# Spreading the attention epilogue over a head's steps and taking the FFN weight quantisation out of the attention loop

## The chip, the cores and the metric

One Trainium2 chip, 8 cores, one batch element of the input on each. All cores run the same program on their own data and exchange nothing. The metric is the device time, in microseconds (us), of the slowest core.

## The reference

```python
x = layernorm(x + attention(x))       # 8 x 2048 x 1024, 16 heads of 64, rotary q and k, softmax
x = layernorm(x + ffn(x))

def ffn(x, weight, bias):             # weight 1024 x 1024
    x_mat = quantize_e4m3(x2d, 1.0).astype(float16)
    w_mat = quantize_e4m3(weight, 1.0).astype(float16)
    return (x_mat @ w_mat.T).astype(float32) + bias
```

Both the activations and the weight of the FFN are rounded to the 8-bit e4m3 grid before the product.

## The kernel before

One core handles 2048 rows of 1024. The program is a list of operations, each with an engine and with tokens it waits for (`Sched.add`, called `A`, and `Sched.dma`, called `DM`). The list is replayed engine by engine: **each engine runs its operations strictly in the order in which they were put on the list**, and a wait blocks everything behind it on the same engine.

It has three stages.

1. Projections, to about 316 us: the input is transposed, q, k and v are computed, and the rotary step is applied.
2. Attention, to about 997 us: 32 steps of the loop over `heads` (four blocks of 512 queries by eight pairs of heads; one such step is called a head here). In a head, `kt` runs over 16 key tiles. `emit_scores` (L384, two matmuls on TensorE into `ps_sc`), `emit_pv` of the tile two before (L412, two matmuls into `ps1`, which has two halves, `pset` 0 and 1, used in turn) and `emit_exp` (L397, one activation of 128x1024 on ScalarE into `PT`) are put on the list in this order. Scores of tile `kt` wait for the exponential of `kt - 2`; an exponential waits for its scores and for the product that read its `PT` slot. The last two products of a head are put on the list in the next head.
   - `emit_post`, called at `kt == 5` of the next head, closes a head: VectorE copies its sums from `ps1` to `oa_sb` (L427), TensorE transposes them back in eight 65x128 pieces (L434), and VectorE takes eight reciprocals (L446) and adds eight scaled pieces to `xf` (L458).
   - `emit_wf_chain(cc)`, called at `kt == 9` of every odd head until eight are done, so in heads 1, 3 to 15, quantises one of eight tiles of the FFN weight, 128x1024. GpSimd issues its load into the single buffer `wfs` (L349) once the chain before has written its result. Then ScalarE takes Abs (L318) and Ln (L320), VectorE two operations (L323, L326), ScalarE Exp (L329), VectorE four operations (L332, L335, L338, L340), of which the last writes `wfq[:, cc, :]`. Each step waits for the one before.
3. Layer norm and FFN, to the end: 16 row tiles go through nine stages in a software pipeline (`stage_fn`), one round for each new tile, the later stages first in a round. The first stage waits for `attn_done`, the last addition to `xf`.

Between 2 and 3 stand these lines (L503 to L506):

```python
    while len(wf_toks) < NC:
        emit_wf_chain(len(wf_toks))
    while post_q:
        emit_post(*post_q.pop(0))
```

Before the change, the first loop finds `len(wf_toks) == NC` (8) and puts nothing on the list; the second closes the last head.

Of the kernel before, what the change touches and what calls it, by code (L numbers as in the profile page):

```python
# [13 lines left out]
NC = D // 128  # L14
# [59 lines left out]
def build_nc():  # L74
# [26 lines left out]
    def sb(name, shape, dt=F32, side="left"):  # L101
        cm = nc.sbuf_tensor(name, list(shape), dt, side=side)
        t = cm.__enter__()
        live_cms.append(cm)
        return t, cm
# [315 lines left out]

        return emit_scores, emit_exp, emit_pv, (hA, hB)

    def emit_post(hA, hB, qc, last_pv, pset):
        base = pset * 1024
        def eva(e, base=base):
            return e.tensor_copy(oa_sb[0:65, :], ps1[0:65, base:base + 1024])  # L427
        t_ev = A("V", eva, waits=[last_pv, trp_done[0], trp_done[1]])
        last_trp = None
        for half in range(2):  # L430
            for t in range(4):
                col0 = base + half * 512 + t * 65
                def trf2(e, half=half, t=t, col0=col0):
                    return e.transpose(ps1[:, col0:col0 + 65],  # L434
                                       oa_sb[0:65, half * 512 + t * 128: half * 512 + (t + 1) * 128],
                                       eye32[0:65, 0:65])
                last_trp = A("T", trf2,
                             waits=[t_ev, t_eye] if (half == 0 and t == 0) else [],
                             inc=(half == 1 and t == 3))
        trp_done[pset] = last_trp  # L440
        last_rc = None
        for j in range(8):
            half, t = j // 4, j % 4
            col0 = base + half * 512 + t * 65
            def rcf(e, j=j, col0=col0):
                return e.reciprocal(rc_sb[:, j:j + 1], ps1[:, col0 + 64:col0 + 65])  # L446
            last_rc = A("V", rcf,
                        waits=[last_trp, prev_div_ref[0]] if j == 0 else [],
                        inc=(j == 7))
        last_div = None  # L450
        for j in range(8):
            half, t = j // 4, j % 4
            h = hA if half == 0 else hB
            col0 = base + half * 512 + t * 65
            qtile = qc * 4 + t
            def dvf(e, h=h, j=j, col0=col0, qtile=qtile):
                xsl = xf[:, qtile, h * 64:(h + 1) * 64]
                return e.scalar_tensor_tensor(  # L458
                    xsl, ps1[:, col0:col0 + 64], rc_sb[:, j:j + 1],
                    xsl, ALU.mult, ALU.add)  # L460
            last_div = A("V", dvf, waits=[last_rc, t_xf] if j == 0 else [],
                         inc=(j == 7))
        div_done[pset] = last_div
        prev_div_ref[0] = last_div
        return t_ev

    heads = [(qc, hp) for qc in range(4) for hp in range(8)]
    post_q = []
# [3 lines left out]
    for idx, (qc, hp) in enumerate(heads):  # L472
        emit_scores, emit_exp, emit_pv, (hA, hB) = attention_head(qc, hp, idx == 0)
        pset = idx % 2
        carry = prev_exp
        sc_tok = emit_scores(0, carry)
        if pending_pv is not None:
            p_emit, e14, e15, p_set, p_args = pending_pv
            p_emit(NT - 2, e14, p_set)
        emit_exp(0, sc_tok)  # L480
        sc_tok = emit_scores(1, carry)
        if pending_pv is not None:
            last_pv_prev = p_emit(NT - 1, e15, p_set)
            post_q.append(p_args + (last_pv_prev, p_set))
            pending_pv = None
        emit_exp(1, sc_tok)
        for kt in range(2, NT):
            sc_tok = emit_scores(kt, carry)
            emit_pv(kt - 2, exp_hist[kt - 2], pset)
            emit_exp(kt, sc_tok)  # L490
            if kt == 5 and post_q:
                emit_post(*post_q.pop(0))
            if kt == 9 and (idx % 2 == 1) and len(wf_toks) < NC:
                emit_wf_chain(len(wf_toks))
        pending_pv = (emit_pv, exp_hist[NT - 2], exp_hist[NT - 1], pset,
                      (hA, hB, qc))
        prev_exp = exp_hist[NT - 1]
        exp_hist = {}
# [6 lines left out]
    while post_q:  # L505
        emit_post(*post_q.pop(0))  # L506
    attn_done = prev_div_ref[0]
    t_wfq = wf_toks[-1]
    attn_done = prev_div_ref[0]
    t_wfq = wf_toks[-1]  # L510

    free(oa_cm); free(PT_cm)
    free(va_cm); free(kT_cm); free(qT_cm)
# [5 lines left out]
    zf, zf_cm = sb("zf", (128, 4, 1024))  # L519
    bf_s, bf_cm = sb("bf_s", (128, D))  # L520
    qs2, qs2_cm = sb("qs2", (128, 3, 1024))
    yf, yf_cm = sb("yf", (128, 6, 1024))
    bar3 = sched.barrier_tokens()
    t_bf = DM("SY", lambda e: e.dma_start(out=bf_s[:], in_=bf_h), waits=bar3)
# [36 lines left out]
    def stage_fn(stg, st):  # L561
# [2 lines left out]
        c0 = (st % 4) * 4  # L564
        c2_ = 16 + par * 4
        if stg == 0:
            deps = [attn_done, t_wfq, rot_use["st1"].get(st % 4)]
            tk["sum"] = A("V", lambda e: e.reduce_sum(stat[:, c0:c0 + 1], xf[:, st, :],
                                                      axis=mybir.AxisListType.X),
                          waits=deps)  # L570
            tk["sq"] = A("S", lambda e: e.activation(wfs[:], xf[:, st, :], AF.Square,
                                                     bias=0.0, scale=1.0,
                                                     accum_out=stat[:, c0 + 1:c0 + 2]),
                         waits=deps + [rot_use["dump"][0]])
# [83 lines left out]
            rot_use["psb4"][par] = tk["tqe"]  # L658
        elif stg == 6:
            poff = par * 1024  # L660
            mm_waits = [tk["tqe"], t_wfq, rot_use["ffn"].get(par)]
            last = None
            for cc in range(NC):
                for c2 in range(2):
                    def mf(e, cc=cc, c2=c2, st=st, poff=poff):
                        return e.matmul(ps1[:, poff + c2 * 512: poff + (c2 + 1) * 512],  # L666
                                        yqT[:, cc, st * 128:(st + 1) * 128],
                                        wfq[:, cc, c2 * 512:(c2 + 1) * 512],
                                        start=(cc == 0), stop=(cc == NC - 1))
                    last = A("T", mf, waits=mm_waits if (cc == 0 and c2 == 0) else [],  # L670
                             inc=(cc == NC - 1 and c2 == 1))
            zs = st % 4
            tk["z1"] = A("V", lambda e, zs=zs, poff=poff: e.tensor_add(  # L673
# [7 lines left out]
        elif stg == 7:  # L681
            zs = st % 4
            deps = [tk["z2"], rot_use["st2"].get(par)]
            tk["sum2"] = A("V", lambda e, zs=zs: e.reduce_sum(
                stat[:, c2_:c2_ + 1], zf[:, zs, :], axis=mybir.AxisListType.X),
                waits=deps)
            tk["sq2"] = A("S", lambda e, zs=zs: e.activation(
                wfs[:], zf[:, zs, :], AF.Square, bias=0.0, scale=1.0,
                accum_out=stat[:, c2_ + 1:c2_ + 2]),
                waits=deps + [rot_use["dump"][0]])  # L690
            rot_use["dump"][0] = tk["sq2"]
            tk["mean2"] = A("V", lambda e: e.tensor_scalar_mul(
                stat[:, c2_ + 2:c2_ + 3], stat[:, c2_:c2_ + 1], 1.0 / D),
                waits=[tk["sum2"]])
            tk["msq2"] = A("V", lambda e: e.tensor_mul(
                stat[:, c2_ + 3:c2_ + 4], stat[:, c2_ + 2:c2_ + 3],
                stat[:, c2_ + 2:c2_ + 3]), waits=[tk["mean2"]])
            tk["var2"] = A("V", lambda e: e.scalar_tensor_tensor(
                stat[:, c2_:c2_ + 1], stat[:, c2_ + 1:c2_ + 2], 1.0 / D,
                stat[:, c2_ + 3:c2_ + 4], ALU.mult, ALU.subtract),  # L700
                waits=[tk["sq2"], tk["msq2"]])
            tk["ln2"] = A("S", lambda e: e.activation(
                stat[:, c2_ + 1:c2_ + 2], stat[:, c2_:c2_ + 1], AF.Ln,
                bias=consts[:, C_EPS:C_EPS + 1], scale=1.0), waits=[tk["var2"], t_k])
            tk["rstd2"] = A("S", lambda e: e.activation(
                stat[:, c2_:c2_ + 1], stat[:, c2_ + 1:c2_ + 2], AF.Exp,
                bias=0.0, scale=-0.5), waits=[tk["ln2"]])
        elif stg == 8:
            zs = st % 4
            tk["o"] = A("V", lambda e, zs=zs: e.tensor_scalar(  # L710
                xf[:, st, :], zf[:, zs, :], stat[:, c2_ + 2:c2_ + 3],
                stat[:, c2_:c2_ + 1], ALU.subtract, ALU.mult), waits=[tk["rstd2"]])
            rot_use["zf"][zs] = tk["o"]
            rot_use["st2"][par] = tk["o"]
            def stf(e, st=st):
                return e.dma_start(out=out_h[st * 128:(st + 1) * 128, :],
                                   in_=xf[:, st, :])
            out_toks.append(DM("SY", stf, waits=[tk["o"]], close=(st == NT - 1)))

    NSTG = 9  # L720
    for r in range(NT + NSTG - 1):
        for stg in reversed(range(NSTG)):
            st = r - stg
            if 0 <= st < NT:
                stage_fn(stg, st)
# [96 lines left out]
```

How the kernel before makes its waits and increments, by code:

```python
    def replay(self, eng_name, engine, sems):  # L58
        names = {"G": ("G", "GC")}.get(eng_name, (eng_name,))
        lastw = {}
        for eng, fn, waits, inc in self.items:
            if eng not in names:
                continue
            for we, wv in waits:
                if lastw.get(we, -1) >= wv:
                    continue
                engine.wait_ge(sems[we], wv)
                lastw[we] = wv
            inst = fn(engine)
            if inc:
                inst.then_inc(sems[eng], 16 if eng in self.DMA else 1)
```

## Time and profile before

| | |
|---|---|
| median of 3 runs | 1241.54 us (1240.52 to 1241.55) |
| the profiled execution's own time | 1243.42 us |
| its span on the slowest core, from first to last instruction | 1241.9 us (cores: 1236.5 to 1241.9 us) |
| TensorE matmul busy | 808.3 us (65%) |
| VectorE (DVE) busy | 537.3 us (43%) |
| ScalarE (ACT) busy | 687.3 us (55%) |
| GpSimd (POOL) busy | 127.6 us (10%) |
| mean granted TensorE clock | 0.88 of full speed |

The span lies 1.5 us below the time of the same execution. The busy shares are averages over three stages with different limits, so they have to be read stage by stage. A granted clock of 1.0 is 2.4 GHz and 0.5 is 1.2 GHz; a value between is a mean over time at the two levels. In the rows, PE is TensorE, PEld its weight loads, SP the sync engine.

### The profile page before, as it was taken

To read this page: it belongs to the slowest core of one execution; us is meant where nothing else is said; L and a number is where in the kernel's file an instruction comes from. 1 tells how busy PE (TensorE), PEld (TensorE's weight loads), DVE (VectorE), ACT (ScalarE), POOL (GpSimd) and SP (SyncE) were. 2 spreads that over 40 slices of the span, in tenths; PEclk is the share of its full clock that TensorE was granted. 3 is DMA by queue.
4 is the path that set the end of the run, shared out by engine and by line. 5 is a ranking of instruction groups with operands and counts; after the bars stand their busy time and mean duration, and the time that the engine had idled before them with its cause. 6 is when DMAs were issued, how large, how long until landed. Compare 5 with 4: busy or idle time off the path is not lost.

```text
span 1241.9 us, 11558 instructions; the slowest of 8 cores (1236.5 to 1241.9 us)
## 1 busy us (share of the span) xinstructions
PE 808.3 (65%) x3584; PEld 284.2 (23%) x3584; DVE 537.3 (43%) x974; ACT 687.3 (55%) x729; POOL 127.6 (10%) x66
## 2 busy tenths in 40 slices
PE   0396765679776766766876878787787815343354
PEld 0342322224222222211211222222222202111121
DVE  4358758753132132132222212112121178888887
ACT  0000000000678888888887888888888864555533
POOL 0045647540000000000000000000000000000000
PEclk9998887789989988988988999999999967766767
DMA  9842151310710000000000000000000000010002
GB/s 132 126 68 60 43 102 34 68 35 1 241 64 1 18 18 1 18 17 5 13 18 1 1 1 1 1 1 1 1 1 1 1 17 1 34 49 36 34 34 85
DMA packets 15131, 42.79 MB, mean 34 GB/s; under 512 B 2144, under 2 KB 2272, under 8 KB 15072
## 3 DMA queue, kind: packets, MB, share of 16 engines
q0 software_dynamic: 6624, 15.73, 7.3%
q1 hardware_dynamic: 8448, 26.33, 7.0%
q8 instruction: 30, 0.49, 0.2%
q14 instruction: 29, 0.24, 0.1%
HBM read 36.81 MB, written 8.39 MB: 36 GB/s over the span
## 4 chain that ended last, share of the span: by engine, by line
PE 33%; ACT 25%; DVE 14%; issue 9%; POOL 7%; DMA 7%; SPq 3%; ACTq 0%; DVEq 0%; POOLq 0%
ACT PT L397 19%; PE ps L412 16%; PE ps_sc L384 11%; PE ps L283 4%; DMA srep_s<-srep 3%; POOL rs L248 2%; POOL rs L246 2%; POOL ro L249 2%; DMA wb<-wqT 1%; SPq L261 1%; DVE zf L673 1%; DMA qT<-ro 1%; PE ps L434 1%; DVE zf L678 1%; PE ps L219 1%
## 5 line engine op out<-in xcount | busy, mean ns | idle before, releaser
L397 ACT ACTIVATE PT<-ps_sc,k_s 128x1024 bf16<-128x1024 f32 x512 | 545.2, 1110 | 93.5 <-PE ps L412 90.6
L412 PE MATMUL ps<-PT,va 128*65 128x512 bf16 x1024 | 332.9, 408 | 0.8 <-ACT PT L397 0.8
L384 PE MATMUL ps_sc<-qT,kT 64*128 64x512 bf16 x1024 | 209.5, 398 | 167.6 <-ACT PT L397 155.5
L427 DVE COPY oa_sb<-ps 65x1024 f32<-65x1024 f32 x32 | 39.1, 1221 | 346.1 <-PE ps L412 346.1
L397 ACT ACT_TABLE_LOAD x1 | 1.3, 1283 | 316.1 <-PE ps_sc L384 316.1
L666 PE MATMUL ps<-wfq,yqT 128*128 128x512 bf16 x256 | 89.2, 524 | 116.6 <-ACT yqT L656 116.6
L219 PE MATMUL ps<-xT,wb 128*128 128x512 bf16 x512 | 124.4, 409 | 58.2 <-DVE qraw L230 50.5
L384 PEld LDWEIGHTS ps_sc<-qT,kT 64*128 64x128 bf16 x1024 | 61.7, 93 | 396.9 <-issue 394.8
L412 PEld LDWEIGHTS ps<-PT,va 128*65 128x65 bf16 x1024 | 73.7, 112 | 125.7 <-issue 125.7
L219 PEld LDWEIGHTS ps<-xT,wb 128*128 128x128 bf16 x512 | 52.8, 104 | 129.5 <-issue 78.1
L446 DVE RECIPROCAL rc_sb<-ps 128x1 f32<-128x1 f32 x256 | 20.1, 151 | 127.2 <-PE ps L434 113.8
L283 PE MATMUL ps<-wb,xT 128*128 128x512 bf16 x256 | 60.0, 399 | 16.2 <-DVE va L293 9.2
L666 PEld LDWEIGHTS ps<-wfq,yqT 128*128 128x128 bf16 x256 | 31.1, 126 | 169.7 <-issue 161.4
L458 DVE SCALAR_TENSOR_TENSOR xf<-ps,rc_sb,xf 128x64 f32<-128x64 f32 x256 | 52.0, 275 | 4.8 <-DMA xf<-x 1.6
L246 POOL TENSOR_TENSOR rs<-qraw,srep_s 128x1024 bf16<-128x1024 bf16 x16 | 39.6, 2473 | 79.2 <-DMA qT<-ro 39.0
L349 POOL DMA_DIRECT2D wfs<-wfT x8 | 4.3, 541 | 365.9 <-DVE wfq L340 314.3
L243 DVE TENSOR_TENSOR rs<-qraw,srep_s 128x1024 bf16<-128x1024 bf16 x16 | 41.7, 2605 | 0.0
L248 POOL TENSOR_TENSOR rs<-qraw,crep_s 128x1024 bf16<-128x1024 bf16 x16 | 41.0, 2561 | 0.0
L177 PE MATMUL psb<-eyebf_s,xb 128*128 128x128 bf16 x128 | 10.4, 254 | 44.7 <-DMA srep_s<-srep 43.6
L244 DVE TENSOR_TENSOR ro<-rs 128x1024 bf16<-128x1024 bf16 x16 | 38.7, 2420 | 1.7
L241 DVE TENSOR_TENSOR rs<-qraw,crep_s 128x1024 bf16<-128x1024 bf16 x16 | 26.5, 1656 | 29.4 <-DMA qT<-ro 20.2
L249 POOL TENSOR_TENSOR ro<-rs 128x1024 bf16<-128x1024 bf16 x16 | 38.1, 2381 | 2.3
(74 smaller groups left out, 583.5 us busy)
## 6 DMA issues: line engine op xcount, KB each, us to landing
xf<-x SPq DMA_DIRECT2D x1, 8192.0 KB, 30.8
out<-xf SPq DMA_DIRECT2D x16, 512.0 KB, 2.6
xb<-x POOLq DMA_DIRECT2D x1, 4096.0 KB, 35.4
qT<-ro SPq DMA_DIRECT2D x32, 128.0 KB, 2.4
kT<-ro SPq DMA_DIRECT2D x32, 128.0 KB, 2.4
wfs<-wfT POOLq DMA_DIRECT2D x8, 512.0 KB, 3.6
wb<-wqT POOLq DMA_DIRECT2D x1, 2048.0 KB, 18.6
wb<-wkT POOLq DMA_DIRECT2D x1, 2048.0 KB, 17.3
```

Of the source, the lines that this page charges most:

```text
L219: return e.matmul(ps[:, nq * 512:(nq + 1) * 512], wb[:, pi, cc, dt * 128:(dt + 1) * 128], xT[:, cc, nq * 512:(nq + 1) * 512], start=(cc == ...
L243: t2 = A("V", lambda e, sl=sl: e.tensor_mul(rs[:, 1, :], qraw[:, 1, sl], srep[:, sl]))
L246: g1 = A("GC", lambda e, sl=sl: e.tensor_mul(rs[:, 2, :], qraw[:, 0, sl], srep[:, sl]), waits=rope_deps if hh == 0 else [g_done])
L248: g2 = A("GC", lambda e, sl=sl: e.tensor_mul(rs[:, 3, :], qraw[:, 1, sl], crep[:, sl]))
L249: g_done = A("GC", lambda e, sl=sl: e.tensor_add(ro[:, 1, sl], rs[:, 2, :], rs[:, 3, :]), waits=[g1, g2])
L283: return e.matmul(ps[:, nv * 512:(nv + 1) * 512], xT[:, cc, st * 128:(st + 1) * 128], wb[:, 0, cc, nv * 512:(nv + 1) * 512], start=(cc == ...
L384: return e.matmul(ps_sc[:, slot, half * 512:(half + 1) * 512], kT[r0:r0 + 64, hp, kt * 128:(kt + 1) * 128], qT[r0:r0 + 64, hp, q0:q0 + 512 ...
L397: return e.activation(PT[:, slot, :], ps_sc[:, slot, :], AF.Exp, bias=consts[:, C_SHIFT:C_SHIFT + 1], scale=0.125)
L412: return e.matmul(ps1[0:65, base:base + 512], va[:, kt, h * 65: h * 65 + 65], PT[:, slot, half * 512:(half + 1) * 512], start=(kt == 0), s ...
L427: return e.tensor_copy(oa_sb[0:65, :], ps1[0:65, base:base + 1024])
L458: return e.scalar_tensor_tensor(xsl, ps1[:, col0:col0 + 64], rc_sb[:, j:j + 1], xsl, ALU.mult, ALU.add)
L666: return e.matmul(ps1[:, poff + c2 * 512: poff + (c2 + 1) * 512], yqT[:, cc, st * 128:(st + 1) * 128], wfq[:, cc, c2 * 512:(c2 + 1) * 512] ...
```

## The change

`emit_post` is cut in three. In the loop over heads, the copy to `oa_sb` goes on the list at `kt == 4`, one transpose at each `kt` from 5 to 12, and the reciprocals and additions at `kt == 13`. The call of `emit_wf_chain` in the loop over heads is removed, and a call is added at the top of the rounds of stage 3. The FFN matmuls wait for one tile of the weight at a time instead of for the last. The squares of the two layer norms, of which only the sum is used, go to a buffer of their own, `dump_t`, instead of `wfs`. The four lines quoted above (L503 to L506) are not in the diff: they stay.

```diff
-    def emit_post(hA, hB, qc, last_pv, pset):
+    def post_evac(hA, hB, qc, last_pv, pset):
         base = pset * 1024
         def eva(e, base=base):
             return e.tensor_copy(oa_sb[0:65, :], ps1[0:65, base:base + 1024])
         t_ev = A("V", eva, waits=[last_pv, trp_done[0], trp_done[1]])
...
+        return (hA, hB, qc, pset, t_ev)
+
+    def post_transpose(state, j, last):
+        hA, hB, qc, pset, t_ev = state
+        base = pset * 1024
+        half, t = j // 4, j % 4
+        col0 = base + half * 512 + t * 65
+        def trf2(e, half=half, t=t, col0=col0):
+            return e.transpose(ps1[:, col0:col0 + 65],
+                               oa_sb[0:65, half * 512 + t * 128: half * 512 + (t + 1) * 128],
+                               eye32[0:65, 0:65])
+        return A("T", trf2, waits=[t_ev, t_eye] if j == 0 else [], inc=(j == 7))
+
+    def post_finish(state, last_trp):
+        hA, hB, qc, pset, t_ev = state
+        base = pset * 1024
         trp_done[pset] = last_trp
...
         div_done[pset] = last_div
         prev_div_ref[0] = last_div
-        return t_ev
+
+    def emit_post(hA, hB, qc, last_pv, pset):
+        state = post_evac(hA, hB, qc, last_pv, pset)
+        last = None
+        for j in range(8):
+            last = post_transpose(state, j, last)
+        post_finish(state, last)
...
+        post_state = [None, None]
         for kt in range(2, NT):
             sc_tok = emit_scores(kt, carry)
             emit_pv(kt - 2, exp_hist[kt - 2], pset)
             emit_exp(kt, sc_tok)
-            if kt == 5 and post_q:
-                emit_post(*post_q.pop(0))
-            if kt == 9 and (idx % 2 == 1) and len(wf_toks) < NC:
-                emit_wf_chain(len(wf_toks))
+            if kt == 4 and post_q:
+                post_state[0] = post_evac(*post_q.pop(0))
+            if post_state[0] is not None and 5 <= kt <= 12:
+                post_state[1] = post_transpose(post_state[0], kt - 5, post_state[1])
+            if kt == 13 and post_state[0] is not None:
+                post_finish(post_state[0], post_state[1])
+                post_state = [None, None]
...
-            deps = [attn_done, t_wfq, rot_use["st1"].get(st % 4)]
+            deps = [attn_done, rot_use["st1"].get(st % 4)]
...
-            tk["sq"] = A("S", lambda e: e.activation(wfs[:], xf[:, st, :], AF.Square,
+            tk["sq"] = A("S", lambda e: e.activation(dump_t[:], xf[:, st, :], AF.Square,
...
-            mm_waits = [tk["tqe"], t_wfq, rot_use["ffn"].get(par)]
+            mm_waits = [tk["tqe"], rot_use["ffn"].get(par)]
             last = None
             for cc in range(NC):
+                mm_waits_cc = [wf_toks[cc]] + (mm_waits if cc == 0 else [])
...
-                    last = A("T", mf, waits=mm_waits if (cc == 0 and c2 == 0) else [],
+                    last = A("T", mf, waits=mm_waits_cc if c2 == 0 else [],
...
     for r in range(NT + NSTG - 1):
+        if r < NC and len(wf_toks) < NC:
+            emit_wf_chain(len(wf_toks))
         for stg in reversed(range(NSTG)):
```

## Rows read from the trace of the kernel before

**Rows 1.** The page: busy tenths and granted clock in 40 equal slices.

```profile
DVE  4358758753132132132222212112121178888887
ACT  0000000000678888888887888888888864555533
PEclk9998887789989988988988999999999967766767
```

**Rows 2.** Busy time by stretch (us busy, instructions), granted clock, stage 3.

```profile
997.00:1241.90 244.90, 98.66 (x394) 40.26 (x394) 199.76 (x305) 115.64 (x192) 0.00 (x0) 0.70 0.09 37
```

**Rows 3.** Timeline of VectorE: the copies that close a head (start, us).

```profile
338.89 1.22 DVE L427 COPY oa_sb<-ps 65x1024 f32<-65x1024 f32 x1 [23.66 <-PE ps L412]
...
704.17 1.22 DVE L427 COPY oa_sb<-ps 65x1024 f32<-65x1024 f32 x1 [11.89 <-PE ps L412]
...
763.91 1.22 DVE L427 COPY oa_sb<-ps 65x1024 f32<-65x1024 f32 x1 [11.82 <-PE ps L412]
...
861.29 1.22 DVE L427 COPY oa_sb<-ps 65x1024 f32<-65x1024 f32 x1 [11.83 <-PE ps L412]
...
979.59 1.22 DVE L427 COPY oa_sb<-ps 65x1024 f32<-65x1024 f32 x1 [11.82 <-PE ps L412]
```

**Rows 4.** Timeline of all engines: the first weight chain.

```profile
349.30 1.05 ACT L318 ACTIVATE qsc<-wfs 128x1024 f32<-128x1024 f32 x1
...
351.69 0.75 DVE L323 TENSOR_SCALAR qsc<-qsc,k_s 128x1024 f32<-128x1024 f32 x1 [3.74 <-ACT qsc L320]
...
353.46 1.15 ACT L329 ACTIVATE qsc<-qsc,k_s 128x1024 f32<-128x1024 f32 x1 [1.88 <-DVE qsc L326]
...
354.71 0.75 DVE L332 TENSOR_SCALAR qsc<-qsc,cder 128x1024 f32<-128x1024 f32 x1 [1.35 <-ACT qsc L329]
...
358.31 0.69 DVE L340 TENSOR_SCALAR wfq<-qsc 128x1024 bf16<-128x1024 f32 x1
...
359.64 0.54 POOL L349 DMA_DIRECT2D wfs<-wfT  x1 [43.03 <-DVE wfq L340]
```

**Rows 5.** Landing times of the eight weight loads, from their line's view.

```profile
DMA to landing us min/median/max: 3.4/3.6/9.9
```

**Rows 6.** The chain that ended last, in stage 1: a landing and its reader.

```profile
100.90 2.31 DMA qT<-ro
103.35 2.63 POOL rs L246
```

**Rows 7.** The chain that ended last, from attention to stage 3.

```profile
995.89 1.11 ACT PT L397
...
997.84 1.23 DVE oa_sb L427
...
1002.52 1.23 DVE stat L568
```

**Rows 8.** Timeline of all engines: the transposes of one head, then a steady stretch.

```profile
806.58 2.12 ACT L397 ACTIVATE PT<-ps_sc,k_s 128x1024 bf16<-128x1024 f32 x2 [0.18 <-PE ps L412]
...
807.32 0.66 PE L434 MATMUL ps<-eye_s,oa_sb 65*128 65x65 f32 x8
...
808.95 2.12 ACT L397 ACTIVATE PT<-ps_sc,k_s 128x1024 bf16<-128x1024 f32 x2 [0.25 <-PE ps L412]
...
812.51 0.39 PE L384 MATMUL ps_sc<-qT,kT 64*128 64x512 bf16 x2 [0.35 <-ACT PT L397]
...
812.83 0.62 PE L412 MATMUL ps<-PT,va 128*65 128x512 bf16 x2
...
813.51 0.39 PE L384 MATMUL ps_sc<-qT,kT 64*128 64x512 bf16 x2
```

**Rows 9.** Groups by line: the transposes of all heads (busy, mean ns of one).

```profile
L434 PE MATMUL ps<-eye_s,oa_sb 65*128 65x65 f32 x256 | 21.1, 225 | 1.5 <-DVE oa_sb L427 1.5
```

**Rows 10.** Timeline of TensorE behind the first weight chain.

```profile
355.75 0.61 PE L384 MATMUL ps_sc<-qT,kT 64*128 64x512 bf16 x2 [5.26 <-ACT PT L397]
...
357.29 0.61 PE L384 MATMUL ps_sc<-qT,kT 64*128 64x512 bf16 x2
```

More of the change, by code:

```diff
@@ L428, in emit_post @@
         t_ev = A("V", eva, waits=[last_pv, trp_done[0], trp_done[1]])
[L429 to L439, printed above, removed]
+        return (hA, hB, qc, pset, t_ev)
[12 more added lines that the diff above has]
+        base = pset * 1024
         trp_done[pset] = last_trp
@@ L507, in build_nc @@
     attn_done = prev_div_ref[0]
-    t_wfq = wf_toks[-1]
     attn_done = prev_div_ref[0]
-    t_wfq = wf_toks[-1]
     free(oa_cm); free(PT_cm)
@@ L521, in build_nc @@
     qs2, qs2_cm = sb("qs2", (128, 3, 1024))
+    dump_t, _dump_cm = sb("dump_t", (128, 1024))
     yf, yf_cm = sb("yf", (128, 6, 1024))
@@ L687, in stage_fn @@
             tk["sq2"] = A("S", lambda e, zs=zs: e.activation(
-                wfs[:], zf[:, zs, :], AF.Square, bias=0.0, scale=1.0,
+                dump_t[:], zf[:, zs, :], AF.Square, bias=0.0, scale=1.0,
                 accum_out=stat[:, c2_ + 1:c2_ + 2]),
```

## The prediction

> **What bounds the kernel now.** I read the spans of the cores first: they lie within 0.4% of each other, so one core stands for all. Then the slices of the page [rows 1]: ScalarE is busy to eight or nine tenths through attention while VectorE idles at one to three; in stage 3 the two change places, with VectorE at eight tenths. The stretch table of stage 3 [rows 2] says the same in us: VectorE 199.76 of 244.90, TensorE 98.66. So in attention a delay of ScalarE costs time and VectorE is free; in stage 3 time on VectorE costs, and in between, where one chain of single steps runs alone, everything costs. Third, the timeline of VectorE, filtered to the copy that closes a head, gives the length of each head without adding anything up [rows 3]. Fourth, the timeline through one weight chain [rows 4], and last the chain of waits across the border between the stages [rows 7].
>
> **Where the weight chains go.** This decides the case, and it is read in the code. The diff removes the call in the heads and adds one in the rounds of stage 3. But the loop `while len(wf_toks) < NC` at L503 to L504 stays. With the call in the heads gone it finds no chain on the list and puts all eight there, one after another, behind the last exponential and ahead of the closing of the last head. The new call then finds eight and does nothing. The chains therefore leave a stage where they cost part of their length and stand in a place where nothing else runs: TensorE has finished its products, and the first operation of stage 3 waits for `attn_done`, which follows the closing of the last head, which is queued on VectorE behind the last chain.
>
> **Step 1, what the heads gain.** The copy of head 0's sums starts at 338.89, that of head 16's at 704.17: 365.28 us for 16 heads, eight with a chain [rows 3]. Without chains, 979.59 - 704.17 = 275.42 us for 14 heads, 19.67 each, or 314.8 for 16. Gain: 365.28 - 314.8 = 50.5 us. This counts the stop of ScalarE and the slow matmuls after it as well. The undisturbed heads from 763.91 to 861.29 take 97.38 / 5 = 19.48 us; the 14 hold 2.7 us more, which I let stand in the price, since the changed heads should look like these. At 19.48 the gain would be 365.28 - 311.6 = 53.7 us. Both ends are kept; I take 50.5.
>
> **Step 2, what a chain costs alone.** From the start of Abs at 349.30 to the end of the last VectorE step at 358.31 + 0.69 = 359.00 is 9.70 us [rows 4]. These steps already wait only for each other, so the same length holds outside attention. GpSimd issues the next load at 359.64, 0.64 us later. The load lands 3.6 us after its issue (median; 3.4 the least) [rows 5]. From a landing to the start of its reader: 100.90 + 2.31 = 103.21 to 103.35, 0.14 us [rows 6]. In the heads the load had more than a head to land, and nobody waited for it. Now the next chain can't start before it, because `wfs` is one buffer and its load waits for the chain before. The period is 9.70 + 0.64 + 3.6 + 0.14 = 14.08 us.
>
> The first load still goes out at the start of attention and is there. So the burst is 7 x 14.08 + 9.70 = 108.3 us. In it 8 x 9.70 = 77.6 us are work and 7 x 4.38 = 30.7 are the newly exposed loads. The longest landing, 9.9 us, is that of one load only; I keep it as an upper bound: 7 x 6.3 = 44 us more. The least, 3.4, takes 1.4 us off. I take the median, as nothing else moves data during the burst.
>
> The Trainium skill (DMA: Bandwidth & Descriptors, Anatomy of one DMA) gives a fixed 2.0 us plus bytes over 436 GB/s for a GpSimd load, 3.2 us for 512 KB. The trace has 3.6 instead. By the page the sum would be 7 x 0.4 = 2.8 us smaller; the row is used.
>
> **Step 3, where the burst lands.** The last exponential ends at 995.89 + 1.11 = 997.00; the copy of the last head starts at 997.84, after two more products [rows 7]. The burst starts right behind the exponential, so it ends at 997.0 + 0.1 + 108.3 = 1105.4, and the copy can follow at 1105.5 instead of 997.84: 107.6 us later, less what step 1 moved the whole forward. The 0.8 us of the products is covered by the burst. From the copy to the first sum of stage 3 it is 4.68 us as before (997.84 to 1002.52). What the burst makes late is everything on the list of every engine but TensorE's two last products; nothing of stage 3 can be done under it, as it all waits for `attn_done`.
>
> **Step 4, the spread transposes.** A pair of steady exponentials starts every 2.30 us; the pair over the eight transposes took 808.95 - 806.58 = 2.37 [rows 8]. The burst of transposes costs 0.07 us a head, 2.2 us in 31 heads, and that is all there is to gain. Eight of them took 0.66 us, 0.08 each. In a steady pair TensorE waits 0.35 us in one gap (before 812.51) and 812.83 + 0.62 to 813.51 = 0.06 in the other. One transpose fits the first; in the second it would push the scores by about 0.02. The next exponential there is started by ScalarE coming free, not by TensorE, as the exponentials run in joined pairs, so this should vanish. I take -2.2 us, and as upper bound 0.08 for each of the four in the tight gaps, 4 x 31 x 0.08 = +10 us.
>
> The closing itself (reciprocals and additions, 2.4 us of VectorE) moves from `kt` 5 to `kt` 13. The next user of that half of `ps1` is the product put on the list at `kt` 2 of the next head, five steps of 1.15 = 5.7 us later. VectorE has no other work now, so this wait isn't reached, by some 3 us. If a step of ScalarE stood in between, up to 3 us would be free. Cost nothing.
>
> **Step 5, the rest.** The separate `dump_t` and the waits by weight tile: nothing. Both tokens are long old when the burst is over, and the order of the squares among themselves stays. The load of the FFN bias starts behind the same barrier and is needed several rounds later. Stage 3 keeps its 244 us; TensorE comes to it after a longer idle time, but it starts that stage slow already (slices of 6 to 7 tenths [rows 1], mean 0.70 [rows 2]) and waits for the others there. Plus or minus 2 us.
>
> **Sum.** +107.6 - 50.5 - 2.2 = +54.9 us. The profiled execution has a span of 1241.9 us and a time of 1243.4, so the changed one should have a span near 1297 and a time near 1298. It lies 1.9 us above the median of the runs, 1241.54; against that median I predict 1296.5 us, 4.4% slower. Differences within 0.2% (2.5 us) can't be told from no change.
>
> **Rivals.**
>
> *A: the chains run in the rounds of stage 3 (other side).* The place is the top of rounds 0 to 7. Their loads would then be hidden by a round. A chain's VectorE work is 353.46 - 351.69 plus 359.00 - 354.71 = 6.06 us [rows 4], and with the waits for ScalarE up to 9.70. On a VectorE that bounds the stage that is 48 to 78 us for eight. With the gain of 52.7 from steps 1 and 4 the kernel ends at -5 to +25: 1237 to 1267 us. It decides at 6.6 us a chain: below that the change is faster. Against it: L503 stands outside the diff. Also, the FFN matmuls of tile 0 go on the list in round 6 and name the token of weight tile 7, which that plan creates in round 7; the list could not even be built. 3%, a third of it faster.
>
> *B: the clock takes back part of step 1.* After a chain, a pair of scores takes 0.61 us instead of 0.39 and steps are 357.29 - 355.75 = 1.54 us apart instead of 1.15 [rows 10, 8]. Of the 53.7 / 8 = 6.7 us that a chain costs its head, ScalarE's stop is 353.46 + 1.15 - 349.30 = 5.3 [rows 4]; the other 1.4 are this slow stretch. If the stretches did not come from the chains but were due about as often anyhow, the eight would stay, 11 us, and 1307.5 would be the time. For it: the first slices of attention show 8 or 9 tenths. Against: after the last chain they show 9 throughout [rows 1]. 7%.
>
> *C: a transpose alone is not as cheap as one of eight.* One has a mean of 225 ns from start to end [rows 9]. If alone it held TensorE for all of that, the tight gaps would each lose 0.225 - 0.06 = 0.165 us: 4 x 31 x 0.165 = 20.5 us, and the 2.2 of step 4 are not gained: +77.6, 1319 us. Against it: the eight ran in 0.66 us with the change from and to other matmuls included, and isolated pieces between other matmuls should pipeline in the same manner. 5%.
>
> The Trainium skill (TensorE: Matmul & The Clock Gate, Part 4: PE-mode transpose) gives about 390 ns for a 128x128 bf16 transpose in isolation and 275 in a kernel's context. By the 275 this rival would cost 4 x 31 x 0.215 = 27 us instead of 20.5. No row shows such a transpose alone.
>
> *D: the exposed loads are slower than the median*, all cores now asking at one moment with nothing between. At 1 to 2 us more each it is 7 to 14 us: 1303 to 1310. They were issued at nearly one moment before, too. Inside the range.
>
> **How the numbers follow.** Forecast 85%, A 3%, B 7%, C 5%. The forecast's bounds: low 1296.5 - 3.2 (clean heads) - 1.4 (landings) - 2 (stage 3) = 1290; high with half of the transposes' bound and 1 us more per load, 1296.5 + 6 + 7 = 1310. The range takes B in and on the low side allows as much again for a landing near the 2.3 us of [rows 6]: 1286 to 1313. Slower 96%, within 0.2% 2%, faster 2%, all but the first from A and what I may have misread in the list.
>
> **What the profile of the changed kernel would show.** Right: copies 19.5 to 19.7 us apart from the first head to the last but one; no L318 operation in attention; eight chains with starts 14.1 us apart, the first near 944 (997 - 52.7), the last done near 1053, with TensorE idle and its granted clock at half; VectorE waiting for ScalarE, and ScalarE for a landing of `wfs`; the copy of the last head about 55 us later than before; steady pairs of exponentials still 2.30 us apart over the transposes. Wrong: chains between operations of stage 3 (A), slow stretches every 45 us in the first half of attention (B), pairs of 2.4 us and more at `kt` 6 to 12 (C), a period above 15 us (D).

## The result

The changed kernel takes 1295.14 us (median of 8 runs, 1293.48 to 1297.09) against 1241.54 of the kernel before (8 runs, 1240.52 to 1243.7): a ratio of 1.043, 95% interval 1.0419 to 1.0442. It is 53.6 us slower, where 54.9 was forecast. The profiled execution has a time of 1294.22 and a span of 1292.7 us. Some executions of every kernel are longer, with a lower granted clock on the cores of one die; all ratios and intervals in this document leave these out, the medians of the experiments take them in.

The page of the changed kernel, busy tenths and granted clock in 40 slices of 32 us, against [rows 1]:

```profile
DVE  4367856842112112112112112112134468888887
ACT  0000000001988888888888888888832245445542
PEclk9997877889999999999999999999955556677678
```

Attention is shorter and at full clock from its start to its end; behind it, where ScalarE was at eight tenths and VectorE took over at once, stand four slices in which both are at two to six tenths and TensorE is granted half its clock. That is the burst. The stretch table shows it alone, and stage 3 behind it against [rows 2] (us; busy and instructions of TensorE, its loads, VectorE, ScalarE, GpSimd; clock, DMA):

```profile
316.00:944.00 628.00, 495.98 (x2292) 169.78 (x2292) 109.49 (x529) 547.05 (x516) 0.41 (x1) 1.00 0.05 15
944.00:1056.00 112.00, 1.10 (x8) 0.94 (x8) 49.13 (x70) 26.39 (x28) 3.70 (x7) 0.50 0.11 38
1056.00:1292.70 236.70, 96.18 (x384) 39.65 (x384) 192.72 (x281) 112.97 (x186) 0.00 (x0) 0.70 0.09 36
```

In the 112 us TensorE runs eight transposes, those that close the last head, and nothing else.

The timeline of VectorE, filtered to the copies, against [rows 3]; the third row is the one-before-last head's, and the fourth, from the chain of waits (start, us), the last head's, which stood at 997.84 before [rows 7]:

```profile
338.47 1.22 DVE L427 COPY oa_sb<-ps 65x1024 f32<-65x1024 f32 x1 [23.45 <-PE ps L412]
357.87 1.22 DVE L427 COPY oa_sb<-ps 65x1024 f32<-65x1024 f32 x1 [3.99 <-PE ps L412]
...
921.70 1.22 DVE L427 COPY oa_sb<-ps 65x1024 f32<-65x1024 f32 x1 [4.00 <-PE ps L412]
```

```profile
1047.02 1.23 DVE oa_sb L427
...
1052.06 1.23 DVE stat L582
```

30 heads take 921.70 - 338.47 = 583.2 us, 19.44 each; before they took 979.59 - 338.89 = 640.7. Attention has gained 57.5 us. The last copy is nevertheless 1047.02 - 997.84 = 49.2 us later, so the burst has cost about 107. The last interval says the same by itself: 1047.02 - 921.70 = 125.32 us now, 997.84 - 979.59 = 18.25 before.

Its second chain in the timeline of all engines, against [rows 4]:

```profile
949.28 0.54 POOL L349 DMA_DIRECT2D wfs<-wfT  x1 [632.87 <-DVE wfq L340]
953.12 1.06 ACT L318 ACTIVATE qsc<-wfs 128x1024 f32<-128x1024 f32 x1 [8.88 <-DMA wfs<-wfT]
...
955.52 0.75 DVE L323 TENSOR_SCALAR qsc<-qsc,k_s 128x1024 f32<-128x1024 f32 x1 [6.88 <-ACT qsc L320]
...
962.13 0.69 DVE L340 TENSOR_SCALAR wfq<-qsc 128x1024 bf16<-128x1024 f32 x1
963.44 0.53 POOL L349 DMA_DIRECT2D wfs<-wfT  x1 [13.62 <-DVE wfq L340]
967.07 1.06 ACT L318 ACTIVATE qsc<-wfs 128x1024 f32<-128x1024 f32 x1 [8.64 <-DMA wfs<-wfT]
```

From Abs to the end of the last step 962.82 - 953.12 = 9.70 us, then 0.62 to the issue, then 3.63 to the next Abs: 13.95. The view of L318 sums the waits for the loads, and gives its first and last start in the line above:

```profile
L318 ACT ACTIVATE qsc<-wfs x8: 1046/1056/1056, 938.9 to 1037.1; 128x1024 f32<-128x1024 f32 x8
  DMA wfs<-wfT: 61.0, 7
```

ScalarE waited seven times for a landing (the 61.0 us also hold the time in which the chain before was still on VectorE, when the load had not even been issued). (1037.1 - 938.9) / 7 = 14.03 us from chain to chain.

### The profile page after: what moved, and what is told of

Its sections match the earlier page's. It is cut to its first block, busy times and chain, and to the rows that moved or that the text cites. A ratio compares the mean times of both kernels' runs of the same rounds, so it can differ in the third digit from the quotient of the medians.

```text
span 1292.7 us, 11565 instructions; the slowest of 8 cores (1284.7 to 1292.7 us)
## 1 busy us (share of the span) xinstructions
PE 791.5 (61%) x3584; PEld 299.7 (23%) x3584; DVE 537.8 (42%) x974; ACT 686.5 (53%) x729; POOL 127.6 (10%) x66
## 4 chain that ended last, share of the span: by engine, by line
ACT 29%; PE 28%; DVE 16%; issue 9%; DMA 8%; POOL 7%; SPq 3%; ACTq 0%; DVEq 0%; POOLq 0%
ACT PT L397 22%; PE ps L412 13%; PE ps_sc L384 9%; PE ps L283 4%; DMA srep_s<-srep 3%; POOL rs L248 2%; POOL rs L246 2%; POOL ro L249 2%; DMA wfs<-wfT 2%; DVE zf L688 1%; DMA wb<-wqT 1%; SPq L261 1%; DMA qT<-ro 1%; DVE zf L693 1%; PE ps L219 1%
## 5 line engine op out<-in xcount | busy, mean ns | idle before, releaser
L412 PE MATMUL ps<-PT,va 128*65 128x512 bf16 x1024 | 318.8, 393 | 0.8 <-ACT PT L397 0.8
L384 PE MATMUL ps_sc<-qT,kT 64*128 64x512 bf16 x1024 | 201.3, 381 | 128.7 <-ACT PT L397 120.2
L219 PE MATMUL ps<-xT,wb 128*128 128x512 bf16 x512 | 127.5, 416 | 55.3 <-DVE qraw L230 48.1
L437 PE MATMUL ps<-eye_s,oa_sb 65*128 65x65 f32 x256 | 56.2, 225 | 108.6 <-DVE oa_sb L427 108.6
L437 PEld LDWEIGHTS ps<-eye_s,oa_sb 65*128 65x128 f32 x256 | 35.8, 143 | 135.1 <-issue 109.1
L318 ACT ACTIVATE qsc<-wfs 128x1024 f32<-128x1024 f32 x8 | 8.4, 1055 | 61.0 <-DMA wfs<-wfT 61.0
```

The lines of the kernel that those rows point to most:

```text
L219: return e.matmul(ps[:, nq * 512:(nq + 1) * 512], wb[:, pi, cc, dt * 128:(dt + 1) * 128], xT[:, cc, nq * 512:(nq + 1) * 512], start=(cc == ...
L384: return e.matmul(ps_sc[:, slot, half * 512:(half + 1) * 512], kT[r0:r0 + 64, hp, kt * 128:(kt + 1) * 128], qT[r0:r0 + 64, hp, q0:q0 + 512 ...
L412: return e.matmul(ps1[0:65, base:base + 512], va[:, kt, h * 65: h * 65 + 65], PT[:, slot, half * 512:(half + 1) * 512], start=(kt == 0), s ...
L437: return e.transpose(ps1[:, col0:col0 + 65], oa_sb[0:65, half * 512 + t * 128: half * 512 + (t + 1) * 128], eye32[0:65, 0:65])
```

## The experiments

The first four kernels ran on one chip together, the last three together; ratios are to the kernel before beside them. Its runs spread more than those of the result above (1245.95 us, 1239.92 to 1262.1, and 1244.51 us, 1239.58 to 1268.11), so the head spacing in the traces decides where a few us matter. Where a time is given from a ratio it is the ratio times 1241.5.

### The spread alone: `e1_chains_back`

```diff
                 post_finish(post_state[0], post_state[1])
                 post_state = [None, None]
+            if kt == 9 and (idx % 2 == 1) and len(wf_toks) < NC:
+                emit_wf_chain(len(wf_toks))
```

> The spread epilogue with the weight chains put back at kt 9 of the odd heads: the change without its move of the chains. If the whole loss is the move, this is no slower than before: the spread is worth 2 us, read from the head spacing (19.40 us after, 19.48 before). In the changed kernel the granted clock was 1.00 in all of attention, while before even the heads without a chain had two short stretches at 1.2 GHz, about 1.4 us each. Theory S: the spread transposes prevent those. Then about 1236.5 us, and no slow stretch from 700 us on. Rival M: the absence of the chains prevents them. Then about 1239.5 us, with slow stretches still there from 700 us on. Rival C of the prediction (a lone transpose is dear) would give over 1250 us.

Measured: ratio 0.9999 (0.9965 to 1.0033). With the chains back in the heads the loss is gone; the forecast gain of 2 us lies inside this interval, so the times alone don't show it. Theory S falls: on seven of the eight cores (not on core 2) heads behind the last chain are still longer, by 1.2 us and more. The copies on core 0, past the last chain:

```profile
696.41 1.22 DVE L427 COPY oa_sb<-ps 65x1024 f32<-65x1024 f32 x1 [4.00 <-PE ps L412]
715.82 1.22 DVE L427 COPY oa_sb<-ps 65x1024 f32<-65x1024 f32 x1 [4.00 <-PE ps L412]
736.54 1.22 DVE L427 COPY oa_sb<-ps 65x1024 f32<-65x1024 f32 x1 [5.31 <-PE ps L412]
755.84 1.22 DVE L427 COPY oa_sb<-ps 65x1024 f32<-65x1024 f32 x1 [4.00 <-PE ps L412]
```

A plain head is 19.41 us, as after the change. One is 20.72: a slow stretch, though the transposes are spread.

### The move alone: `e2_bunched_posts`

```diff
-            if kt == 4 and post_q:
-                post_state[0] = post_evac(*post_q.pop(0))
-            if post_state[0] is not None and 5 <= kt <= 12:
-                post_state[1] = post_transpose(post_state[0], kt - 5, post_state[1])
-            if kt == 13 and post_state[0] is not None:
-                post_finish(post_state[0], post_state[1])
-                post_state = [None, None]
+            if kt == 5 and post_q:
+                emit_post(*post_q.pop(0))
```

> The move of the chains alone: all eight behind attention, the epilogue again in one piece at kt 5. Theory (the move is the whole loss): burst of 108 us, heads 19.48 us apart, 1297 us. By theory S of the first run the short stretches at 1.2 GHz come back in attention, four of them, and it is 1302 us; by rival M the clock stays at full speed through attention and it is 1297.

Measured: 1295.48 us, ratio 1.0413 (1.035 to 1.0475). The move alone makes the loss. Copies on core 2 (the slowest core, 0, reached its first copy 9.5 us later, at 346.26):

```profile
336.75 1.22 DVE L427 COPY oa_sb<-ps 65x1024 f32<-65x1024 f32 x1 [23.66 <-PE ps L412]
356.23 1.22 DVE L427 COPY oa_sb<-ps 65x1024 f32<-65x1024 f32 x1 [9.66 <-PE ps L412]
...
922.11 1.22 DVE L427 COPY oa_sb<-ps 65x1024 f32<-65x1024 f32 x1 [12.11 <-PE ps L412]
```

The last row's head is one with a small slip of 0.28 us; the changed kernel has the same slip, about every eighth head. 30 heads take 922.11 - 336.75 = 585.4 us against 583.2 with the spread: 2.1 us for the spread. On none of the eight cores is a head longer than 19.78, so the slow stretches of the undisturbed heads went with the chains and not with the bunched transposes: rival M holds here. The profiles of `e3_two_buffers` and `e4_rounds`, also without chains in the heads, have no head above 19.7 us on any core either.

### The loads of the burst hidden: `e3_two_buffers`

```diff
+    wfs2, wfs2_cm = sb("wfs2", (128, 1024), side="right")
...
+    def emit_wf_load(cc):
+        buf = (wfs, wfs2)[cc % 2]
+        ld_waits = list(bar2) if cc < 2 else [wf_toks[cc - 2]]
...
     def emit_wf_chain(cc):
-        ld_waits = list(bar2) if cc == 0 else [wf_toks[cc - 1]]
...
+        if cc == 0:
+            emit_wf_load(0)
+            emit_wf_load(1)
+        elif cc + 1 < NC:
+            emit_wf_load(cc + 1)
```

> The changed kernel with a second buffer for the weight loads, so that the load of tile cc + 1 goes out before chain cc runs. My account of the burst: 8 x 9.7 us of dependent steps and 7 x 4.3 us of exposed load. Then the starts of Abs move from 14.0 to 9.7 or 9.8 us apart and the time falls by 30 us to 1265. Rival: the waits for the load only cover something else (another wait of the same length takes their place, or the loads are slowed as they run beside the chain), and it stays above 1280.

Measured: 1264.57 us, ratio 1.0141 (1.0075 to 1.0208), so about 1259. The rival, above 1280, falls. Timeline of ScalarE, starts of Abs (L319 here) in the burst:

```profile
952.28 1.06 ACT L319 ACTIVATE qsc<-wfs 128x1024 f32<-128x1024 f32 x1 [4.49 <-DVE wfq L341]
...
962.08 1.06 ACT L319 ACTIVATE qsc<-wfs 128x1024 f32<-128x1024 f32 x1 [4.48 <-DVE wfq L341]
```

9.80 us apart, and the wait is now for the chain before, not for a landing. The loads were 7 x (14.03 - 9.80) = 30 us of the burst. The copies agree: from the last copy but one to the last it is 95.7 us on all eight cores, where the changed kernel's slowest core has 125.32.

### The chains in the rounds of stage 3: `e4_rounds`

```diff
-    while len(wf_toks) < NC:
-        emit_wf_chain(len(wf_toks))
...
+    def wf_buf(cc):
+        return (lambda: wfs[:], lambda: zf[:, 2, :], lambda: zf[:, 3, :])[cc % 3]
...
     for r in range(NT + NSTG - 1):
-        if r < NC and len(wf_toks) < NC:
-            emit_wf_chain(len(wf_toks))
+        if r == 0:
+            for cc in range(3):
+                emit_wf_load(cc)
+        for _ in range(2):
+            if len(wf_toks) < NC:
+                emit_wf_chain(len(wf_toks))
```

The scratch of the chains is `yf[:, 3:6]`, one set for all of them, as before.

> What the added call in stage 3 says: the loop behind attention is taken out, and two chains go on the list ahead of each of rounds 0 to 3, with three load buffers and scratch of their own. (Two per round, since the FFN products of row tile 0 need all eight weight tiles in round 6.) Rival A of the prediction, priced for eight chains at 6.06 to 9.7 us of VectorE each, against 57.5 us gained in attention: 1232 to 1262 us. If VectorE is held for the full length of a chain, as its in-order list suggests, 1262; if ScalarE's steps run ahead and the early rounds have free VectorE time, 1240 or less.

Measured: 1272.24 us, ratio 1.0211 (1.0157 to 1.0266), so about 1268, above the range expected; the lower end of the interval, 1261, touches it. ScalarE and VectorE on core 2:

```profile
951.71 1.06 ACT L318 ACTIVATE yf<-wfs 128x1024 f32<-128x1024 f32 x1 [11.33 <-DMA wfs<-wfT]
...
961.51 1.06 ACT L318 ACTIVATE yf<-zf 128x1024 f32<-128x1024 f32 x1 [4.49 <-DVE wfq L340]
...
971.31 1.06 ACT L318 ACTIVATE yf<-zf 128x1024 f32<-128x1024 f32 x1 [3.44 <-DVE wfq L340]
```

```profile
970.52 0.69 DVE L340 TENSOR_SCALAR wfq<-yf 128x1024 bf16<-128x1024 f32 x1
971.13 1.21 DVE L571 TENSOR_REDUCE stat<-xf 128x1 f32<-128x1024 f32 x1
973.71 0.75 DVE L323 TENSOR_SCALAR yf<-yf,k_s 128x1024 f32<-128x1024 f32 x1 [1.37 <-ACT yf L320]
```

Chains stay 9.80 us apart even with an operation of stage 3 between them (L571). ScalarE can't run ahead, as the next Abs waits for the chain before (its scratch), and VectorE, in order, stands with the waiting step at its head: 8 x 9.8 = 78 us, plus 5.4 for the first load, which here goes out only when attention has ended (issued at 946.56, the last copy being at 941.22). In all it is 1269.9 - 941.22 = 328.7 us from the last copy to the end, against 245.7 in the changed kernel: 83 us more. The 9.7 us was the right price per chain; the first load was left out, and the early rounds hid next to nothing.

### Chains back in the heads, cut up: `e5_interleaved`, `e6_abs_on_vector`, `e7_at_borders`

The chain is cut into five pieces: `wf_load` and `wf_abs`, `wf_ln` (ScalarE), `wf_me` (two steps of VectorE), `wf_exp` (ScalarE), `wf_end` (four steps of VectorE). In `e6_abs_on_vector` and `e7_at_borders`, `wf_abs` is two operations of VectorE. In `e5_interleaved` and `e6_abs_on_vector` a chain lies in one head:

```diff
+            if idx % 2 == 1 and idx < 2 * NC:
+                if kt == 5:
+                    wf_c = wf_load(len(wf_toks))
+                    wf_abs(wf_c)
+                if kt == 7:
+                    wf_ln(wf_c)
+                if kt == 7:
+                    wf_me(wf_c)
+                if kt == 11:
+                    wf_exp(wf_c)
+                if kt == 13:
+                    wf_end(wf_c)
```

In `e7_at_borders` it is spread over two heads, with the steps of ScalarE ahead of a head's first exponential:

```diff
+        if idx % 2 == 1 and idx < 2 * NC:
+            wf_ln(wf_c)
+        if idx % 2 == 0 and 2 <= idx <= 2 * NC:
+            wf_exp(wf_c)
         emit_exp(0, sc_tok)
...
+            if kt == 2 and idx % 2 == 1 and idx < 2 * NC:
+                wf_me(wf_c)
+            if kt == 2 and idx % 2 == 0 and 2 <= idx <= 2 * NC:
+                wf_end(wf_c)
+            if kt == 8 and idx % 2 == 0 and idx < 2 * NC:
+                wf_c = wf_load(len(wf_toks))
+                wf_abs(wf_c)
```

> Chains back in the odd heads, but cut up: Abs behind the exponential of kt 5, Ln of kt 7, the first two VectorE steps at kt 7, Exp behind kt 11, the rest at kt 13, so that ScalarE does not stand still for VectorE. Of the 57.5 us that eight chains cost the heads before, 8 x 3.34 = 26.7 are ScalarE's own work. Theory (the rest is the stop and the slow clock behind it): 1241.5 - 57.5 + 26.7 = 1211 us, granted clock 1.0 through attention. Rival: the slow stretches come with any delay of TensorE by an extra ScalarE step; then about 11 us more, 1222.

> As e5_interleaved, with the absolute value taken by VectorE (two operations, 2.0 us, in its idle time) instead of ScalarE. 8 x 1.05 us less of ScalarE: 8 us below e5_interleaved, 1202 to 1203. If VectorE's time in attention were not free, as the theory has it, no gain over e5_interleaved.

> As e6_abs_on_vector, with the two ScalarE steps of a chain at the border between two heads, ahead of the first exponential of a head, one per border. There ScalarE waits 1.19 us for TensorE instead of 0.18, and a step takes 1.15. Theory: the 16 steps fit these gaps and cost 0.1 to 0.2 us each, so 1241.5 - 57.5 + 2 to 3 = 1187 us, faster than both kernels. Rival: a step there delays the exponential by its full length, as in the middle of a head: 1241.5 - 57.5 + 18.4 = 1202.

| | median of runs, us | ratio (95%) | extra per chain in the heads, us |
|---|---|---|---|
| before | 1244.51 | 1 | 53.7 / 8 = 6.7 |
| `e5_interleaved` | 1214.77 | 0.9704 (0.9672 to 0.9736) | 2.15 |
| `e6_abs_on_vector` | 1204.58 | 0.9666 (0.9614 to 0.9719) | 1.5 |
| `e7_at_borders` | 1194.58 | 0.9599 (0.9575 to 0.9623) | 0.07 |

The extra of `e5_interleaved` from its copies on core 2, a head with a chain and one without; 21.55 against 19.41:

```profile
337.51 1.22 DVE L471 COPY oa_sb<-ps 65x1024 f32<-65x1024 f32 x1 [24.43 <-PE ps L456]
359.06 1.22 DVE L471 COPY oa_sb<-ps 65x1024 f32<-65x1024 f32 x1 [0.61 <-PE ps L456]
378.47 1.22 DVE L471 COPY oa_sb<-ps 65x1024 f32<-65x1024 f32 x1 [4.06 <-PE ps L456]
```

That is less than the 3.34 us of ScalarE work in a chain. In the timeline of ScalarE the pair of exponentials behind Abs starts 344.20 - 341.23 = 2.97 us after the one before instead of 2.30, so a step of 1.05 us costs 0.67: the 0.18 us that ScalarE otherwise waits there are used, and each operation starts about 0.1 us before the end of the one ahead of it.

```profile
341.23 2.12 ACT L441 ACTIVATE PT<-ps_sc,k_s 128x1024 bf16<-128x1024 f32 x2 [0.18 <-PE ps L456]
343.25 1.05 ACT L364 ACTIVATE qsc<-wfs 128x1024 f32<-128x1024 f32 x1
344.20 2.11 ACT L441 ACTIVATE PT<-ps_sc,k_s 128x1024 bf16<-128x1024 f32 x2
```

Cutting a chain up takes some 4.5 of its 6.7 us away: the time in which ScalarE, in order, stood waiting for VectorE in the middle of it, and the slow matmuls that followed. The granted clock of this core is 1.00 from 340 to 600 us, and no head with a chain is longer than 21.84 us on any core, so the rival (any extra step of ScalarE brings a slow stretch) falls. By ratio the kernel ends at 1205 us where 1211 was expected, since the steps cost less than their length. `e6_abs_on_vector` ends by ratio at 1200, in line with the 1202 to 1203 expected, but it was to gain 8 us on `e5_interleaved` and the heads gain 8 x 0.65 = 5 us, as Abs had cost 0.67 and not 1.05.

Timeline of ScalarE in `e7_at_borders`, at one border, and two copies 17 heads apart:

```profile
382.20 2.12 ACT L443 ACTIVATE PT<-ps_sc,k_s 128x1024 bf16<-128x1024 f32 x2 [0.18 <-PE ps L458]
384.22 1.14 ACT L371 ACTIVATE qsc<-qsc,k_s 128x1024 f32<-128x1024 f32 x1
385.51 2.12 ACT L443 ACTIVATE PT<-ps_sc,k_s 128x1024 bf16<-128x1024 f32 x2
```

```profile
347.95 1.21 DVE L473 COPY oa_sb<-ps 65x1024 f32<-65x1024 f32 x1
...
678.46 1.22 DVE L473 COPY oa_sb<-ps 65x1024 f32<-65x1024 f32 x1 [4.00 <-PE ps L458]
```

The pairs start 385.51 - 382.20 = 3.31 us apart over the chain's step. Over a border without one it is the same: 801.98 - 798.68 = 3.30 in the kernel before. 330.51 us for 17 heads is 19.44 each, the spacing of the changed kernel without any chain. Only the first of the 16 steps shows: the pair behind it starts 346.70 - 343.10 = 3.60 us after the one before, not 3.30. From there to the last pair, at 946.24, it is 599.5 us, against 599.3 in the changed kernel (337.59 to 936.91). So the eight chains cost 0.3 + 0.2 = 0.5 us together, 0.07 each; the rival's 18.4 us are ruled out. `e7_at_borders` beats the kernel before by 4.0% and the changed one by 8%.

By ratio it ends at 1192 us, 5 above what was expected. Its heads are no longer than forecast; its slowest core came to its first copy at 347.95 instead of 338.47, with a granted clock of 0.81 over the first 316 us where the changed kernel had 0.88. On core 0 of the same execution the first copy stood at 330.41, with 0.88 over those 316 us, so this differs between the cores of one execution; what sets it these runs don't say.

## Why the prediction was right

- **Where the chains go.** Right, and it decides the result: all eight stand between the last exponential and the last copy, with none among the rounds. `e1_chains_back` puts them back and the loss is gone; `e2_bunched_posts` moves only them and has all of it.
- **Step 1**, forecast 50.5 us, came out larger: of 57.5 gained over 30 heads, 2.1 are the spread's and 55.4 the chains'. I had let the slow stretches of the last 14 heads stand in the price. They went with the chains in this profile and in `e2_bunched_posts`. This term is the one that was mis-sized. The clean spacing (53.7) was the better end, and it too was short, by the stretches behind head 16 that it leaves in the kernel before.
- **Step 2**: 9.70 us forecast and measured; period 14.08 forecast, 14.03 measured; burst 108.3 forecast, 1047.10 - 938.9 = 108.2 measured (the end of the last L340 at 1046.41 + 0.69). `e3_two_buffers` confirms the split into work and exposed loads. Rival D (slower loads) did not occur: the median landing was again 3.6 us. The 3.2 us that the Trainium skill (DMA: Bandwidth & Descriptors, Anatomy of one DMA) gives are again not what the rows show.
- **Step 4**: forecast -2.2, measured -2.1 (`e2_bunched_posts` against the changed kernel). Lone transposes are cheap. In the timeline of the changed kernel, a wide gap and then a tight one:

```profile
757.40 2.12 ACT L397 ACTIVATE PT<-ps_sc,k_s 128x1024 bf16<-128x1024 f32 x2 [0.18 <-PE ps L412]
...
758.15 0.22 PE L437 MATMUL ps<-eye_s,oa_sb 65*128 65x65 f32 x1
...
758.66 0.39 PE L384 MATMUL ps_sc<-qT,kT 64*128 64x512 bf16 x2 [0.29 <-ACT PT L397]
...
758.99 0.62 PE L412 MATMUL ps<-PT,va 128*65 128x512 bf16 x2
...
759.44 0.22 PE L437 MATMUL ps<-eye_s,oa_sb 65*128 65x65 f32 x1
...
759.67 0.39 PE L384 MATMUL ps_sc<-qT,kT 64*128 64x512 bf16 x2
...
759.70 2.12 ACT L397 ACTIVATE PT<-ps_sc,k_s 128x1024 bf16<-128x1024 f32 x2 [0.18 <-PE ps L437]
```

  Each has its 0.22 us from start to end. In the wide gap TensorE's idle time before the scores only shrinks from 0.35 to 0.29. In the tight gap, which rival C priced, the transpose starts before the product ahead of it ends (759.44 against 759.61), and the scores follow that product by 0.06 us, as they did without a transpose [rows 8]. The pairs stay 2.30 apart. Rival C took the time from start to end for time in which TensorE is held. The sum beside it, with the 275 ns that the Trainium skill (TensorE: Matmul & The Clock Gate, Part 4: PE-mode transpose) gives, does the same.
- **Step 5**: stage 3 from the last copy to the end took 245.7 us instead of 244.1, within the 2 us allowed.
- **Rival A** was ruled out by the code. `e4_rounds`, the nearest to the added lines that was run (two chains a round, loads issued ahead), is still slower, by 1.6 to 2.7%: its 9.8 us a chain lie above the 6.6 at which that rival turns.
- **Rival B** failed in the other direction: no head on any of the eight cores of the changed kernel's profile is longer than 19.70 us.
- **The range.** Its lower end, 1286, leaves 4 us below the 1290 for a landing near 2.3 us; that landing would have taken 7 x 1.3 = 9 us off. No load came near it: the shortest landing on the slowest core was 3.5 us.

The terms with their measured sizes: 1047.02 - 938.9 - 0.84 = 107.3 (burst to the copy, less the two products that it covers) - 55.4 - 2.1 - 0.4 (an earlier first copy) + 1.6 (stage 3) = +51.0, beside 1292.7 - 1241.9 = 50.8 between the two spans and 53.6 between the medians. That the forecast lies within 1.4 us of the medians is partly luck. The gain of step 1 was sized 5 us too small; against the difference of the two spans the forecast is 4.1 us too high, and the rest closed because the profiled execution before lay 1.9 us above its median and the profiled execution after 0.9 us below.

## What to carry to other kernels

A condition in a loop (`while len(done) < N`) that does nothing today takes over everything as soon as the work ahead of it is taken away; read the whole way of such a list, not the lines of the diff. Work that leaves the critical engine's loop has to be priced in full where it lands: in a stage border with one buffer, its whole latency and its loads count, and here that was twice what it had cost in the loop. The cheap place for a chain of small dependent steps is one step at a time, where the engine of that step already waits for another, so that each answer comes while other work runs.

## What the runs showed of the hardware

TensorE's granted clock fell to 1.2 GHz in short stretches at each stop of a chain in the heads of the kernel before, and now and then later on. At the first chain TensorE had nothing to run for 5.26 us, up to 355.75 [rows 10]; the clock was 1.00 of full speed to 352, 0.50 from 354 to 358 and 1.00 again from 360 to 362. Without chains in the heads (the changed kernel, `e2_bunched_posts`, `e3_two_buffers`, `e4_rounds`) no core shows a longer head. But it isn't only the stops. On core 6 of `e5_interleaved`, behind the last chain, with nothing in the heads but their own work, seven heads in a row took (859.66 - 716.30) / 7 = 20.48 us instead of 19.41:

```profile
716.30 1.22 DVE L471 COPY oa_sb<-ps 65x1024 f32<-65x1024 f32 x1 [5.49 <-PE ps L456]
736.78 1.22 DVE L471 COPY oa_sb<-ps 65x1024 f32<-65x1024 f32 x1 [5.39 <-PE ps L456]
...
859.66 1.22 DVE L471 COPY oa_sb<-ps 65x1024 f32<-65x1024 f32 x1 [5.39 <-PE ps L456]
879.23 1.22 DVE L471 COPY oa_sb<-ps 65x1024 f32<-65x1024 f32 x1 [4.29 <-PE ps L456]
```

```profile
720.00:880.00 160.00, 131.01 (x567) 42.78 (x566) 27.32 (x136) 139.19 (x126) 0.00 (x0) 0.93 0.00 1
```

The granted clock was 0.93 there; on core 2 it was 0.99 over the same time, which holds one longer head. The longest idle stretch of TensorE in a head is 1.36 us on both cores, so a longer stop does not tell them apart. In `e6_abs_on_vector` cores 4 and 5 have such heads at the first chains only (the first 23.48 and 22.70 us instead of 20.9; on core 4 the granted clock is 0.76 from 340 to 380 us). What starts and ends such a row is open.
